# A recommendation tower: lookups of table pairs, a later table 23, and finer pieces of the products between the layers

### What is the reference?

```python
e = jnp.stack([tbl_0[ids[:, 0]], tbl_1[ids[:, 1]], ..., tbl_26[ids[:, 26]]], axis=1)   # 512 x 27 x 128
z = einsum('bfd,bgd->bfg', e, e)[:, i, j]            # 351 pairs, i > j
h = concatenate([z.reshape(512, -1), dense_ctx], 1)  # 512 x 367
h = maximum(h @ W_top1 + b_top1, 0)                  # 367 -> 512
h = maximum(h @ W_top2 + b_top2, 0)                  # 512 -> 256
y = h @ W_top3                                       # 256 -> 1
```

### What was edited?

Of the thirteen tables the first two are looked up singly, the next ten as five pairs: one VectorE instruction makes the one-hot of a chunk for both tables (1,024 columns, 768 in the last pair), and TensorE uses its two halves. Ids are shifted for a pair at a time, and a pair is copied out in one instruction. The warm-up of TensorE works on data that VectorE sets, and not on the identity. Ids of four tables, not three, are spread by TensorE. The ring of tables read in holds five, not seven. Table 23 is looked up late for tile 3 alone and gathered for tiles 0 to 2. The products go in eighths of a tile, not quarters, the layers in single blocks, and the order of TensorE's work behind the lookups is new. The examples of a tile are laid in another order on the host, and copies out of PSUM read in order.

```diff
@@ -22,39 +22,46 @@
 ROWS_1250 = (6, 12, 13, 14, 15, 19, 23, 24, 25)
 ONEHOT = [0, 1, 2, 5, 8, 16, 18, 20, 21, 26, 25, 24, 23]
 CHUNKS = [10 if f in ROWS_1250 else 8 for f in ONEHOT]
-CHUNKS_MAX = max(CHUNKS)
 BASE = [sum(CHUNKS[:o]) for o in range(len(ONEHOT) + 1)]
 NO = len(ONEHOT)
 EARLY = NO - 1
-HALF_TILES = TILES // 2
-HALF = HALF_TILES * P
 LATE = [EARLY - 1, EARLY]
-LATE_BASE = [0, CHUNKS[LATE[0]]]
+LATE_TILES = [2, 1]
+LATE_COLUMNS = [n * P for n in LATE_TILES]
 GATHERED = [f for f in range(NF) if f not in ONEHOT] + ONEHOT[EARLY:]
 NG = len(GATHERED)
 SLOT_FEATURE = GATHERED + ONEHOT[:EARLY]
 SLOT = {o: NG + o if o < EARLY else NG - 1 for o in range(NO)}
-HALVED = 2
+SINGLES = 2
+DUOS = (EARLY - SINGLES) // 2
 GROUPS = (NG + 3) // 4
-ONEHOT_CHUNKS = 12
-SPLIT = 3
-RAW = 7
-RAW_CHUNKS = BASE[RAW]
-RAW_AT = [BASE[o] % RAW_CHUNKS for o in range(NO)]
-WARM_START = [2, 1]
-SPREAD = 3
-IDS_RING = 5
+DUO_BASE = [sum(CHUNKS[SINGLES + 2 * n] for n in range(d)) for d in range(DUOS + 1)]
+SINGLE_CHUNKS = BASE[SINGLES]
+RING = 6
+SPLIT = 4
+SPLIT_AT = [o % SPLIT * 8 for o in range(LATE[0] - 1)] + [16, 26, 0]
+SPLIT_CHUNKS = 36
+RAW = 5
+RAW_AT = [o % RAW * 8 for o in range(LATE[0] - 1)] + [0, 10, 20]
+RAW_AFTER = [o - RAW for o in range(LATE[0] - 1)] + [6, 7, 8]
+RAW_CHUNKS = 8 * RAW
+LOOKUPS = SINGLES + DUOS + 1
+WARM_UPS = 4
+WARM_COLUMNS = 112
+SPREAD = 4
+IDS_AT = [2 * B, 3 * B]
+LATE_IDS_AT = 2 * B
 ROW_TILES = 3
-FILLS = 4
+FILLS = 8
 FILL_QUADS = QUADS // FILLS
 BANK_QUADS = QUADS // 2
-BESIDE_LOOKUP = {4: ["turn.0.0", "turn.0.1"], 6: ["turn.0.2", "turn.0.3"], 9: ["turn.1.0", "turn.1.1"]}
+BESIDE_DUO = {0: ["turn.0.0", "turn.0.1"], 1: ["turn.0.2", "turn.0.3"], 3: ["turn.1.0", "turn.1.1"]}
 EMB_USES = """
 turn.0.0 turn.0.1 turn.0.2 turn.0.3 turn.1.0 turn.1.1
-turn.1.2 turn.1.3 turn.2.0 turn.2.1 late.0 late.1 fold.0 turn.2.2 turn.3.0 turn.2.3 fold.1 turn.3.1
-turn.3.2 turn.3.3 fold.2 fold.3
+turn.1.2 turn.2.0 turn.1.3 late.0 turn.2.1 turn.2.2 late.1 fold.0 turn.2.3 turn.3.0 fold.1 turn.3.1
+fold.2 turn.3.2 turn.3.3 fold.3
 """
...
 def group_slots(t, g):
-    return range(4 * g, min(4 * g + 4, NG if t < HALF_TILES else NG - 1))
+    return range(4 * g, min(4 * g + 4, NG if t < TILES - LATE_TILES[1] else NG - 1))
 def early_tiles(o):
-    return TILES if o != LATE[0] else HALF_TILES
+    return TILES if o != LATE[0] else TILES - LATE_TILES[0]
+def duo_tables(d):
+    return SINGLES + 2 * d, SINGLES + 2 * d + 1
...
-        def load_ids(sp, o):
-            if o >= SPREAD + IDS_RING:
-                sp.wait_ge(ids_shifted, o - IDS_RING + 1)
-            sp.dma_start(ids_all[:, (o - SPREAD) % IDS_RING, :],
-                         ids_oh[o * B:(o + 1) * B].partition_broadcast(P)).then_inc(ids_all_in[o - SPREAD], 16)
+        def load_ids(sp, d):
+            if d >= 3:
+                sp.wait_ge(ids_shifted, SINGLES + d - 2)
+            first = SINGLES + 2 * d
+            if d < DUOS:
+                sp.dma_start(ids_all[:, d % 2, :],
+                             ids_oh[first * B:(first + 2) * B].partition_broadcast(P)).then_inc(ids_all_in[d], 16)
+            else:
+                sp.dma_start(ids_all[:, d % 2, 0:LATE_COLUMNS[1]],
+                             ids_oh[NO * B - LATE_COLUMNS[1]:NO * B].partition_broadcast(P)).then_inc(ids_all_in[d], 16)
...
+                    load_ids(sp, (o - SINGLES) // 2)
                 if o >= RAW:
-                    sp.wait_ge(lo_made, lowered_through(o - RAW + 1))
+                    sp.wait_ge(lo_made, lowered(RAW_AFTER[o], 1))
                 load_table(sp, o)
             load_weights(sp)
...
         @block.tensor
         def _(pe):
-            def warm_up(count):
-                for _ in range(count):
-                    nc.tensor.matmul(dots_ps[:, 0, 0:P], ident[:, :], ident[:, :], start=True, stop=True)
+            def warm_up():
+                pe.wait_ge(warm_set, 1)
+                for _ in range(WARM_UPS):
+                    nc.tensor.matmul(dots_ps[0:WARM_COLUMNS, 0, 0:WARM_COLUMNS], warm, warm,
+                                     start=True, stop=True)
...
                     if part == "lo":
                         mm.then_inc(onehot_used, 1)
+            def lookup_duo(d):
+                if d >= 1:
+                    pe.wait_ge(lookup_copied, SINGLES + d - 1)
+                tables_d = duo_tables(d)
+                count = CHUNKS[tables_d[0]]
+                starts = [half.start for half in halves(tables_d[0])]
+                for c in range(count):
+                    pe.wait_ge(duo_made, DUO_BASE[d] + c + 1)
+                    for o in tables_d:
+                        if c == 0:
+                            pe.wait_ge(hi_made, parts_through(o))
+                        if c in starts:
+                            pe.wait_ge(lo_made, lowered(o, starts.index(c)))
+                        nc.tensor.matmul(lookup_ps(o), chunk_of(table_hi, o, c), onehot_of(o, c),
+                                         start=(c == 0), stop=False)
+                        mm = nc.tensor.matmul(lookup_ps(o), chunk_of(table_lo, o, c), onehot_of(o, c),
+                                              start=False, stop=(c == count - 1))
+                    mm.then_inc(duo_used, 1)
...
                 for c in range(CHUNKS[o]):
-                    pe.wait_ge(late_onehot_made, LATE_BASE[i] + c + 1)
-                    nc.tensor.matmul(emb_ps[:, n % 2, 0:HALF], hi_rows(o, c), late_onehot(i, c),
+                    pe.wait_ge(late_onehot_made, c + 1)
+                    ids_c = late_onehots(c)[:, i * LATE_COLUMNS[0]:i * LATE_COLUMNS[0] + LATE_COLUMNS[i]]
+                    nc.tensor.matmul(emb_ps[:, n % 2, 0:LATE_COLUMNS[i]], chunk_of(table_hi, o, c), ids_c,
                                      start=(c == 0), stop=False)
-                    mm = nc.tensor.matmul(emb_ps[:, n % 2, 0:HALF], lo_rows(o, c), late_onehot(i, c),
+                    mm = nc.tensor.matmul(emb_ps[:, n % 2, 0:LATE_COLUMNS[i]], chunk_of(table_lo, o, c), ids_c,
                                           start=False, stop=(c == CHUNKS[o] - 1))
                 mm.then_inc(turned, 1)
...
             def dots_fill(t, fill):
                 if fill == 0:
-                    pe.wait_ge(lookup_copied, EARLY)
+                    pe.wait_ge(lookup_copied, LOOKUPS - 1 if t == 0 else LOOKUPS)
                     wait_copied(emb_use["turn", t, GROUPS - 1])
-                    if t >= HALF_TILES:
-                        wait_copied(emb_use["late", 1])
+                    for i in range(2):
+                        if t >= TILES - LATE_TILES[i]:
+                            wait_copied(emb_use["late", i])
                     if t >= 2:
                         pe.wait_ge(dots_turned, 2 * (t - 1))
                 for i in range(fill * FILL_QUADS, (fill + 1) * FILL_QUADS):
                     at = i % BANK_QUADS * NF
                     for j in range(4):
                         mm = nc.tensor.matmul(dots_bank(t, i)[32 * j:32 * j + NF, at:at + NF],
-                                              emb_t[:, t, i, j, :], emb_t[:, t, i, j, :],
+                                              emb_t[:, t * P + 4 * i + j, :], emb_t[:, t * P + 4 * i + j, :],
                                               start=True, stop=True)
...
-            def layer1(t, half):
-                if t == 0:
-                    pe.wait_ge(weights_in, 16 * 9)
-                pe.wait_ge(fold_copied, t + 1)
-                if t >= 1 and half == 1:
+            def layer1(t, part):
+                if part == 0:
+                    if t == 0:
+                        pe.wait_ge(weights_in, 16 * 9)
+                    else:
+                        pe.wait_ge(h1_done_v, t * M1 // 2)
+                    pe.wait_ge(fold_copied, t + 1)
+                if t >= 1 and part == M1 // 2:
+                    pe.wait_ge(h1_done_s, t * M1 // 2)
                     pe.wait_ge(h2_biased, t)
-                for n in h1_order(t)[half * M1 // 2:(half + 1) * M1 // 2]:
-                    for k in (KT - 1, *range(KT - 1)):
-                        sum_block(t, n, k)
+                n = h1_order(t)[part]
+                for k in (KT - 1, *range(KT - 1)):
+                    sum_block(t, n, k)
...
-            def layer2(t, half):
-                pe.wait_ge(h1_done_v, (t + 1) * M1 // 2)
-                pe.wait_ge(h1_done_s, (t + 1) * M1 // 2)
-                ks = h1_order(t)
-                for k in ks[half * M1 // 2:(half + 1) * M1 // 2]:
-                    mm = nc.tensor.matmul(h2_ps(t), h1[:, k, :], w2_sb[:, k, :],
-                                          start=(k == ks[0]), stop=(k == ks[-1]))
-                if half == 1:
+            def layer2(t, part):
+                k = h1_order(t)[part]
+                if part == 0:
+                    pe.wait_ge(h1_done_v, (t + 1) * M1 // 2)
+                    pe.wait_ge(h1_done_s, (t + 1) * M1 // 2)
```

(264 more changed lines are left out.)

106 lines of the change are left out of this document (53 added, 53 removed).

### What does the profiler show before the change?

How to read it: one execution, slowest core, us unless ns; L and a number is a source line. 1 busy time by engine, 2 the same in 40 slices (tenths; PEclk the granted TensorE clock), 3 DMA queues, 4 the chain that set the end, 5 groups by cost and what they waited for, 6 DMA issues and landing times.

```text
span 101.2 us, 3482 instructions
## 1 busy us (share of the span) xinstructions
PE 96.3 (95%) x1485; PEld 80.1 (79%) x1485; DVE 70.0 (69%) x186; ACT 51.6 (51%) x75; POOL 62.1 (61%) x68
## 2 busy tenths in 40 slices
PE   3999999998999999999999999999999999997992
PEld 3577888875888888678888898988988988985890
DVE  1399999999999999999999970622522237225510
ACT  3734999764897696777863622321520072022212
POOL 4777777878788777778878777777777700000000
PEclk9999999999999999999999999999999999999999
DMA  2989999999989899542111122222222210000000
GB/s 41 291 305 269 396 380 381 384 388 374 377 269 308 253 352 269 147 121 73 47 50 39 52 52 62 52 60 57 55 57 55 60 32 0 6 6 0 0 7 0
DMA packets 7152, 15.51 MB, mean 153 GB/s; under 512 B 1978, under 2 KB 2750, under 8 KB 7136
## 3 DMA queue, kind: packets, MB, share of 16 engines
q1 hardware_dynamic: 5136, 11.42, 33.4%
q0 software_dynamic: 1856, 3.80, 13.4%
q10 hardware_dynamic: 144, 0.06, 0.2%
HBM read 15.27 MB, written 0.00 MB: 151 GB/s over the span
## 4 chain that ended last, share of the span: by engine, by line
PE 93%; DVE 2%; ACT 1%; issue 1%; POOL 1%; POOLq 0%; DVEq 0%
PE dots_ps L413 45%; PE dots_ps L464 12%; PE emb_ps L448 7%; PE layer_s_ps L516 5%; PE layer_v_ps L494 4%; PE layer_s_ps L494 4%; PE dots_ps L494 3%; PE emb_ps L426 3%; PE emb_ps L428 2%; PE dots_ps L380 2%; PE emb_ps L479 2%; PE layer_v_ps L388 1%; PE layer_v_ps L530 1%; PE layer_s_ps L530 1%; DVE table_lo L752 1%
## 5 line engine op out<-in xcount | busy, mean ns | idle before, releaser
L371 POOL DMA_INDIRECT rows<-in_tbl,ids_sb x58 | 60.5, 1043 | 18.5 <-issue 17.2
L413 PE MATMUL dots_ps<-onehot,table_hi 125*128 125x512 f32 (+1 forms) x100 | 37.5, 399 | 0.4 <-DVE onehot L763 0.3
L763 DVE TENSOR_SCALAR onehot<-ids_rel 125x512 fp32r<-125x512 f32 (+1 forms) x100 | 36.7, 427 | 1.6 <-ACT ids_rel L636 1.6
L413 PE MATMUL dots_ps<-onehot,table_lo 125*128 125x512 f32 (+1 forms) x100 | 36.5, 389 | 0.0
L413 PEld LDWEIGHTS dots_ps<-onehot,table_hi 125*128 125x128 f32 x100 | 19.4, 195 | 6.3 <-issue 1.3
L413 PEld LDWEIGHTS dots_ps<-onehot,table_lo 125*128 125x128 f32 x100 | 19.4, 194 | 3.5
L752 DVE TENSOR_TENSOR table_lo<-table,table_hi 125x512 fp32r<-125x512 f32 (+1 forms) x26 | 18.5, 716 | 0.0
L621 ACT CAST table_hi<-table 125x1024 fp32r<-125x1024 f32 (+2 forms) x15 | 15.0, 1004 | 3.4 <-DMA table<-in_tbl_by_p 3.4
L641 ACT COPY emb_t<-dots_ps 128x512 f32<-128x512 f32 (+1 forms) x12 | 13.3, 1108 | 6.6 <-PE dots_ps L413 6.6
L464 PE MATMUL dots_ps<-emb_t 128*27 128x27 f32 x1024 | 13.0, 193 | 0.4
L464 PEld LDWEIGHTS dots_ps<-emb_t 128*27 128x27 f32 x1024 | 10.9, 104 | 3.1 <-issue 1.3
(11 more groups left out here) (56 smaller groups left out, 72.7 us busy)
## 6 DMA issues: line engine op xcount, KB each, us to landing
table<-in_tbl_by_p SPq DMA_DIRECT2D x9, 512.0 KB, 9.7
ids_all<-in_ids_oh SPq DMA_DIRECT2D x10, 256.0 KB, 8.6
table<-in_tbl_by_p SPq DMA_DIRECT2D x3, 640.0 KB, 5.8
w_sb<-in_w SPq DMA_DIRECT2D x2, 512.0 KB
rows<-in_tbl,ids_sb POOLq DMA_INDIRECT x58, 5.3
table<-in_tbl_by_p SPq DMA_DIRECT2D x2, 256.0 KB, 3.0
w_sb<-in_w SPq DMA_DIRECT2D x1, 222.0 KB
w_sb<-in_w SPq DMA_DIRECT2D x1, 128.0 KB
```

The lines of the kernel that those rows point to most:

```text
L371: nc.gpsimd.indirect_dma_start(rows[:, t % ROW_TILES, slot, :], None, tables[SLOT_FEATURE[slot]], bass.IndirectOffsetOnAxis(ap=ids_sb[:, a ...
L413: mm = nc.tensor.matmul(bank, rows_c, onehot[0:TP, (BASE[o] + c) % ONEHOT_CHUNKS, 0:early_tiles(o) * P], start=(n == 0), stop=(n == len(st ...
L763: nc.vector.tensor_single_scalar(onehot[0:TP, n % ONEHOT_CHUNKS, cols], ids_rel[0:TP, o % 2, cols], float(c), op=ALU.is_equal).then_inc(on ...
```

### How long did it take before?

| what | before |
|---|---|
| median of 3 runs | 103.29 us |
| the profiled execution: its time, its span | 103.06 us, 101.2 us |
| TensorE (PE) busy | 96.3 us, 95% |
| VectorE (DVE) busy | 70.0 us, 69% |
| ScalarE (ACT) busy | 51.6 us, 51% |
| POOL busy | 62.1 us, 61% |
| granted clock of TensorE | 9 (90% or more) in each of the 40 slices |
| first matmul of a lookup, start | 5.34 us |
| busy VectorE, 12 to 50 us | all of it |
| DMA busy, 8 to 40 us | 97 to 103% |

### Faster or slower?

New time over old: 1.0147, so slower.

The change makes the kernel slower: 104.85 us (median of 6 runs) against 103.33 us, a ratio of 1.0147, 95% interval 1.0118 to 1.0175. The profiled execution of the changed kernel took 105.29 us, its span is 103.6 us; runs went from 104.14 us, so it is one of the longer ones. Without the run of 106.06 us, the only one whose mean granted clock was not 1.00 but 0.984, the median is 104.41 us.

The account below looks back on a forecast made before the run. TensorE was taken as busy for 95% of the span, with the last gather, landing at about 84.0, limiting the gain: products 1.4 us earlier, tail about 0.4, together 1.8 to 1.9 us; 101.4 us, range 100.0 to 102.5.

Parts of the forecast that it names:

- The products in eighths save 2 us: TensorE's products behind the lookups: cutting them into eighths of a tile, not quarters, should save 2 us more.
- the 1.75 us for half a tile: Products in the chain of waits before: half a tile took 1.25 us where layers ran before it, up to 1.75 elsewhere.
- The lookups end 2.5 to 3 us earlier: Lookups: paired one-hots save VectorE about 0.11 us a pair, some 4.5 us; lookups end 2.5 to 3 us earlier.
- The narrower late lookup saves up to 1 us: Late lookup on TensorE: being narrower, it saves up to 1 us, less 0.1 for a transpose.
- The last gather, one more than before, sets the end: POOL's 59 gathers: the last lands at about 84.0; TensorE waits from 80; products end at 89.0, 1.4 us earlier.
- The part behind the products gets 0.4 us shorter: Tail behind the products: loses about 0.4 us, one matmul and not two of layer 2 left behind the last fold.
- The named way to the other side: TensorE, having idled for the gather, works at half pace, about 2.5 us more than saved; 104.0 us; slower 0.07.

### Why was the prediction wrong?

**Main cause.** The new order of TensorE's work behind the lookups made the kernel slower. With the old order put back and everything else of the change kept, the kernel took 0.9979 of the time before (0.9954 to 1.0005), with the new order 1.0147 (1.0118 to 1.0175). In the profiles of these two, which differ in the order alone, the stretch from the first product to the end of the products took 35.39 us with the old order and 37.76 with the new. The order costs in two ways, and both are seen in the profile of the changed kernel.

- **Borders.** Each stretch of products between other work costs about 0.2 us at its two ends: six matmuls of layer 1 take 0.86 us between products and 0.67 us apart from them, an eighth of the products 0.35 us and 0.31. The change went from 10 stretches to 20, which makes about 2 us; layers, turns and folds, the work at these borders, took 18.89 us instead of 16.84. The products write 32-partition strips of PSUM, four examples at a time, and the layers the whole of it. The Trainium skill's page "TensorEngine Tiling (Array Packing)", Key Properties, says that changing the tiling mode drains TensorE; the 0.19 us at each block of a layer agree with it, though no run here shows the drain itself.
- **Instructions that have not come.** Twice, for 0.93 and 0.76 us, TensorE stood inside the products. These waits stay at a fixed count of TensorE's instructions: with 75 instructions put in ahead, they moved from behind weight load or matmul number 1,176 to 1,102 and from 2,691 to 2,617. Waits stand a whole number of some 252 such records apart, which with TensorE's semaphore waits between them is 256 instructions. The trace has fetches of 16 KB on an instruction queue (12 of them, 0.20 MB in all). Counted in steps of 256 from the first wait, a border lies at 60.63 us and the next one at this wait; in between a block was fetched, from 62.08 to 63.01 us, and TensorE went on at 64.41. So it is behind each border that a fetch starts, 0.3 to 1.5 us behind it in this part of the changed kernel, and where TensorE had to wait, in any of the runs, it went on 2.8 to 3.8 us after it had passed the border before. In the dense part of either kernel no two fetches begin less than 3.4 us apart. A block holds some 126 matmuls with their weight loads; that many products, at 10.9 ns each, take 1.4 us (an estimate from the 0.35 us of 32), and the same number of layer matmuls at 0.11 us takes 14 us. So a stretch in which products are dense runs ahead of the fetches, and a stretch of layers does not use them. The change puts the products of tiles 0 to 2 close together, then 7 us of layers and turns with no products at all, then those of tile 3. The kernel before spread them, and its longest such wait was 0.08 us. The Trainium skill's page "Runtime: NRT & Kernel Launch", Instruction fetch mechanics, has the blocks of 16 KiB and 256 instructions, with which the distance agrees; it also says that crossing a border is mostly hidden, and there the trace does not agree: it cost up to 2.39 us in the run with 75 instructions more. There the measurement decides.

The two work against each other. With the changed kernel's order made coarse (8 stretches), layers, turns and folds took 2.1 us less (16.81 instead of 18.89), but the products 2.3 us more (16.20 instead of 13.93), with new waits of 0.93 and 1.00 us; at 105.36 us it was no faster.

The steps of the prediction, one by one:

- *The products in eighths save 2 us.* This step fails, and it is the one that turned the sign. They did run faster where they ran, by 0.5 us of 12.76. It took the 1.75 us for half a tile as a cost that shorter stretches remove, and priced neither the borders (about +2.0 us) nor the waits for instructions (+1.69 us in the profiled execution).
- *The lookups end 2.5 to 3 us earlier, since VectorE sets their early pace (64 matmuls in 16.51 us, 258 ns each, later ones 230 ns).* The sign was right, the size was not: 0.6 us. The reading of the 16.51 us was wrong. What they have above 64 times 0.23 us is 1.8 us, and it lies in the first eight matmuls, 0.43 us apart or more, up to 8.9 us: TensorE at half its later pace. Behind that it ran at its own pace, 0.23 us for 512 columns; VectorE stands in that part of the chain of waits for 1.2 us alone, at 23.1 us. In the changed kernel the lookups started 0.27 us sooner, but the half pace lasted until 10.4 us and not 8.9: by 16 us TensorE had started 37 matmuls of lookups, before 39, by 22 us 63 and 65. A shorter half pace would not have helped there. In the run with 75 instructions more it ended at 8 us; TensorE then waited for VectorE, which still makes the one-hots of the first two tables singly, and the 33rd matmul started at 14.96 us, in the changed kernel at 14.98. VectorE saved 0.08 us a chunk, estimated were 0.11.
- *The narrower late lookup saves up to 1 us.* It saved 0.1 us at most: 20 matmuls of 128 columns take 0.112 us each and those of 256 columns 0.12. The two late lookups together went from 5.04 to 4.94 us.
- *The last gather, one more than before, sets the end: TensorE is at its turn by 80 us, waits for it until 84.0, and the products end 5 us behind it.* This path failed too. The row had landed by 82.3 us, and TensorE came to the turn that needs it only at 87.01, 7 us later than forecast, and needed 5.8 us from there to the end of the products, 0.76 of it a wait for instructions. The 59 gathers took 0.99 us each on average, 58 before 1.04.
- *The part behind the products gets 0.4 us shorter.* It got 0.2 us shorter.
- *The named way to the other side: TensorE idles for the gather and then runs at half its pace.* In the profiled execution it did not happen: it never idled for the gather, and the mean granted clock was 1.00. In one of the six runs (106.06 us) the mean was 0.984, as in the run with 75 instructions more, where the clock fell behind the wait of 2.39 us; what idled there was TensorE waiting for instructions. The chance of slower, 7%, stood on this alone, and the way in which it came out slower was not among the rivals.

What stays open: how large the waits for instructions are in the executions that were not profiled (the runs of the changed kernel go from 104.14 us up, the profiled one took 105.29), and so how the 1.7% divides between borders and waits on average.

### What carries over to other kernels?

Before fine pieces of small matmuls are put between large ones, price each border from the profile: compare the same block of work beside the small ones and apart from them, and multiply by the number of borders added. Where an engine runs many very short instructions, look for pieces of "issue" inside them and for the fetches on the instruction queue; the order should spread the short instructions evenly over the time, rather than pack them and then leave a stretch without. And a saving on an engine that sets the pace in one stretch counts only for that stretch: count the instructions done by a few points in time, and see from where on the other engine is at its own pace.

### What did the runs show of the hardware?

- TensorE's instructions come in blocks of 256, some 252 weight loads and matmuls and the semaphore waits between them (16 KB). Where TensorE had waited at a border, the next fetch began 1.1 to 1.7 us behind it; the fetch of a block that was waited for took 0.9 to 1.4 us, and its first instruction started 1.2 to 1.6 us behind the fetch's end.
- An fp32r matmul of 128 columns (125 rows, 128 weights) took 0.112 us, one of 256 columns 0.12, one of 512 columns 0.23.
- TensorE ran its first matmuls of 512 columns at 0.43 us, half its later pace, until 7.8 to 11.5 us of the span; the end differed by 2.6 us between two kernels with the same start. The profile prints a granted clock of 1.00 there, but where the trace has records of the clock at all, they start only where the half pace ends (at 9.08 us in the kernel before, at 11.62 in the kernel before with its products cut finer, at 8.01 in the changed kernel with 75 instructions more), so that 1.00 is no reading of it.
